# Top-1 expert routing in a four-stage transformer kernel: one-hot matmuls replaced by indexed DMAs through DRAM

### Which function is being tuned?

```python
S, E, C = 2048, 8, 256
gates = jax.nn.softmax(x @ wg, axis=-1)
mask1 = jax.nn.one_hot(jnp.argmax(gates, axis=-1), E)
locations1 = jnp.cumsum(mask1, axis=0) - 1.0
mask1 = mask1 * (locations1 < C)
gates1_s = jnp.sum(gates * mask1, axis=1)
loc_sc = jax.nn.one_hot(jnp.sum(locations1 * mask1, axis=1).astype(jnp.int32), C)
combine_weights = jnp.einsum('se,sc->sec', gates1_s[:, None] * mask1, loc_sc)
dispatch_mask = (combine_weights > 0).astype(x.dtype)
dispatched = jnp.einsum('sec,sm->ecm', dispatch_mask, x)
h = jax.nn.gelu(jnp.einsum('ecm,emf->ecf', dispatched, w1) + b1[:, None, :])
expert_out = jnp.einsum('ecf,efm->ecm', h, w2) + b2[:, None, :]
out = jnp.einsum('sec,ecm->sm', combine_weights, expert_out)
```

### Which lines change?

Both one-hot stages of a top-1 call go. DVE turns each token's slot into an integer index (dropped tokens get 4095, which lies beyond the bound of 2047 and is skipped). POOL clears a tile of zeros and SP stores it over a DRAM tensor of slot rows. POOL then issues 16 indirect DMAs, each of which writes the 128 normalised rows of a token tile to their slots. SP loads the slot rows back in four parts, and TensorE transposes them for the up projections. SP stores each expert's rows to a second DRAM tensor; when all eight are stored, POOL issues 16 indirect DMAs that fetch each token's row into the zeroed tile, and DVE adds them to x. The softmax's sum and reciprocal move behind the slots on DVE. Splitting into high and low parts, on ACT, POOL and DVE, goes too. The declarations of tiles and semaphores are cut from the diff.

```diff
--- before.py
+++ after.py
+    slot_rows = nc.dram_tensor(f"t1_slot_rows_{tag}", (S, M), F32, kind="Internal").ap()
+    expert_rows = nc.dram_tensor(f"t1_expert_rows_{tag}", (S, M), F32, kind="Internal").ap()
+    NOWHERE = 2 * S - 1
...
-        slot_iota = sb("t1_slot_iota", [P, S])
+        token_rows = sb("t1_token_rows", [P, NT, M])
...
+        def slots_of(rows, c):
+            return rows.rearrange("(t p) m -> p t m", p=P)[:, c * TPC:(c + 1) * TPC, :]
+        @block.sync
+        def _(sp):
+            sp.wait_ge(rows_zero, 1)
+            sp.dma_start(slot_rows.rearrange("(t p) m -> p t m", p=P), token_rows[:]).then_inc(slots_zero, 16)
+            sp.wait_ge(scattered, NT * 16)
+            for c in range(NCH):
+                sp.dma_start(xd[:, c * TPC:(c + 1) * TPC, :], slots_of(slot_rows, c)).then_inc(xd_loaded[c], 16)
+            for e in range(E):
+                sp.wait_ge(eo_ready, e + 1)
+                sp.dma_start(expert_rows.rearrange("(t p) m -> p t m", p=P)[:, 2 * e:2 * e + 2, :],
+                             eo[:, 2 * e:2 * e + 2, :]).then_inc(stored, 16)
         @block.gpsimd
         def _(pool):
-            for c in range(NCH):
-                rows = slice(c * TPC, (c + 1) * TPC)
-                pool.wait_ge(hi_ready, c + 1)
-                nc.gpsimd.tensor_tensor(xn_lo[:, rows, :], xn[:, rows, :], xn_hi[:, rows, :].bitcast(F32),
-                                        ALU.subtract).then_inc(lo_ready, 1)
+            nc.gpsimd.memset(token_rows[:], 0.0).then_inc(rows_zero, 1)
+            pool.wait_ge(slots_zero, 16)
             pool.wait_ge(slot_ready, 1)
-            nc.gpsimd.tensor_tensor(slot_diag[:], k.ident[:].unsqueeze(1).to_broadcast([P, NT, P]),
-                                    broadcast_last(slot_kept, P), ALU.mult).then_inc(diag_ready, 1)
+            for t in range(NT):
+                nc.gpsimd.indirect_dma_start(slot_rows[:, :], bass.IndirectOffsetOnAxis(slot_index[:, t:t + 1], 0),
+                                             xn[:, t, :], None, bounds_check=S - 1, oob_is_err=False)\
+                    .then_inc(scattered, 16)
+            pool.wait_ge(rows_zero, 1)
+            pool.wait_ge(stored, E * 16)
+            for t in range(NT):
+                nc.gpsimd.indirect_dma_start(token_rows[:, t, :], None, expert_rows[:, :],
+                                             bass.IndirectOffsetOnAxis(slot_index[:, t:t + 1], 0),
+                                             bounds_check=S - 1, oob_is_err=False).then_inc(returned[t // TPC], 16)
...
             nc.scalar.activation(ex[:], shifted[:], ACT.Exp).then_inc(ex_ready, 1)
             for c in range(NCH):
-                rows = slice(c * TPC, (c + 1) * TPC)
-                nc.scalar.activation(xn_hi[:, rows, :], xn[:, rows, :], ACT.Copy).then_inc(hi_ready, 1)
-            for c in range(NCH):
-                act.wait_ge(row_in_psum, c + 1)
-                nc.scalar.activation(slot_row[:, c * CH:(c + 1) * CH], ps[:, c, :], ACT.Copy).then_inc(row_ready, 1)
-            for c in range(NCH):
-                act.wait_ge(gathered, c + 1)
+                act.wait_ge(turned, c + 1)
                 nc.scalar.activation(xdT[:, c * CH:(c + 1) * CH], ps[:, 4 + c, :], ACT.Copy).then_inc(xd_ready, 1)
             act.wait_ge(k.t1_loaded, 64)
...
-            for c in range(NCH):
-                act.wait_ge(back, c + 1)
-                nc.scalar.activation(xdT[:, c * CH:(c + 1) * CH], ps[:, c, :], ACT.Copy).then_inc(back_ready, 1)
...
             dve.wait_ge(ex_ready, 1)
-            nc.vector.tensor_reduce(row_sum, ex[:], X_AXIS, ALU.add)
             link(nc.vector.tensor_reduce(best_ex, ex[:], X_AXIS, ALU.max))
-            nc.vector.reciprocal(r_sum, row_sum)
             link(nc.vector.tensor_tensor(score[:], ex[:], broadcast_last(best_ex, E), ALU.is_equal))
-            nc.vector.tensor_tensor(gate, best_ex, r_sum, ALU.mult)
             link(nc.vector.tensor_tensor(score[:], score[:], k.rank[:], ALU.mult))
             link(nc.vector.tensor_reduce(best_rank, score[:], X_AXIS, ALU.max))
-            nc.vector.tensor_scalar(half_gate, gate, 0.5, None, ALU.mult)
             link(nc.vector.tensor_tensor(mask[:, :, 1:NT + 1].rearrange("p e t -> p t e"), score[:],
                                          broadcast_last(best_rank, E), ALU.is_equal))
...
                                          mask[:].rearrange("p e t -> p (e t)"), 0.0, ALU.mult, ALU.add)\
                 .then_inc(mask_ready, 1)
             counts = ps[:, 1, 0:E * NT].rearrange("p (e t) -> p e t", e=E)
-            nc.vector.tensor_tensor(own_base[:], k.base_slot[:], mask[:, :, 1:NT + 1], ALU.mult)
+            link(nc.vector.tensor_tensor(own_base[:], k.base_slot[:], mask[:, :, 1:NT + 1], ALU.mult))
+            nc.vector.tensor_reduce(base_own, own_base[:].rearrange("p e t -> p t e"), X_AXIS, ALU.add)
             dve.wait_ge(counts_ready, 1)
             link(nc.vector.tensor_tensor(own[:], counts, mask[:, :, 1:NT + 1], ALU.mult))
-            nc.vector.tensor_reduce(base_own, own_base[:].rearrange("p e t -> p t e"), X_AXIS, ALU.add)
             link(nc.vector.tensor_reduce(cnt_own, own[:].rearrange("p e t -> p t e"), X_AXIS, ALU.add))
             nc.vector.tensor_scalar(keep, cnt_own, float(CAP), None, ALU.is_lt)
             link(nc.vector.tensor_tensor(slot, cnt_own, base_own, ALU.add))
-            link(nc.vector.scalar_tensor_tensor(out=slot, in0=slot, scalar=1.0, in1=keep, op0=ALU.add, op1=ALU.mult))
-            link(nc.vector.tensor_scalar(slot_kept, slot, -1.0, None, ALU.add))
-            nc.vector.sem_inc(slot_ready, 1)
-            for t in range(NT):
-                if t >= 2:
-                    dve.wait_ge(onehot_used, t - 1)
-                nc.vector.tensor_scalar(onehot[:, t % 2, :], slot_iota[:], slot_kept[:, t:t + 1], None,
-                                        ALU.is_equal).then_inc(onehot_ready, 1)
-            def expert_out(e):
+            link(nc.vector.scalar_tensor_tensor(out=slot, in0=slot, scalar=-float(NOWHERE), in1=keep, op0=ALU.add,
+                                                op1=ALU.mult))
+            nc.vector.tensor_scalar(slot_index[:], slot, float(NOWHERE), None, ALU.add).then_inc(slot_ready, 1)
+            link(nc.vector.tensor_reduce(row_sum, ex[:], X_AXIS, ALU.add))
+            link(nc.vector.reciprocal(r_sum, row_sum))
+            link(nc.vector.tensor_tensor(gate, best_ex, r_sum, ALU.mult))
+            link(nc.vector.tensor_scalar(half_gate, gate, 0.5, None, ALU.mult))
+            for e in range(E):
                 dve.wait_ge(down_done, e + 1)
                 rows = ps[:, 4 + e % 4, 0:2 * M].rearrange("p (t m) -> p t m", m=M)
-                exact = eo[:, 2 * e:2 * e + 2, :]
-                link(nc.vector.tensor_tensor(exact, rows, b2[:, e:e + 1, :].to_broadcast([P, 2, M]), ALU.add))
-                link(nc.vector.tensor_copy(eo_hi[:, 2 * e:2 * e + 2, :], exact))
-                nc.vector.tensor_tensor(eo_lo[:, 2 * e:2 * e + 2, :], exact,
-                                        eo_hi[:, 2 * e:2 * e + 2, :].bitcast(F32), ALU.subtract).then_inc(eo_ready, 1)
-            def onehot_back(n):
-                c, j = n // NT, n % NT
-                m = n - BACK
-                if m >= 0 and m % NT == NT - 1:
-                    dve.wait_ge(back, m // NT + 1)
-                elif m >= 0:
-                    dve.wait_ge(onehot_used, NT - 1 + (m + 1) - (m + 1) // NT)
-                nc.vector.tensor_scalar(onehot_at(n), slot_row[:, c * CH:(c + 1) * CH], k.slot_of_row[:, j:j + 1],
-                                        None, ALU.is_equal).then_inc(onehot_ready, 1)
-            def update(c):
-                dve.wait_ge(tokens_back, c + 1)
-                for i in range(TPC):
-                    t = c * TPC + i
+                nc.vector.tensor_tensor(eo[:, 2 * e:2 * e + 2, :], rows, b2[:, e:e + 1, :].to_broadcast([P, 2, M]),
+                                        ALU.add).then_inc(eo_ready, 1)
+            for c in range(NCH):
+                dve.wait_ge(returned[c], TPC * 16)
+                for t in range(c * TPC, (c + 1) * TPC):
                     last = nc.vector.scalar_tensor_tensor(
-                        out=k.x[:, t, :], in0=ps[:, 4 + c, i * P:(i + 1) * P], scalar=half_gate[:, t:t + 1],
+                        out=k.x[:, t, :], in0=token_rows[:, t, :], scalar=half_gate[:, t:t + 1],
                         in1=k.x[:, t, :], op0=ALU.mult, op1=ALU.add)
                 link(last)
                 for t in range(c * TPC, (c + 1) * TPC):
                     nc.vector.bn_stats(k.stats[:, t, :], k.x[:, t, :])
-            dve.wait_ge(row_ready, NCH)
-            dve.wait_ge(gathered, NCH)
-            for n in range(BACK):
-                onehot_back(n)
-            for e in range(E):
-                expert_out(e)
-            for n in range(BACK, NCH * NT):
-                onehot_back(n)
-                if n > NT and n % NT == NT - 2:
```

(75 more changed lines are left out.)

### What does the profiler show before the change?

One profiled execution on the slowest core, in us unless ns is written; L12 is line 12 of the kernel. 1 busy time (PEld: TensorE's weight loads), 2 busy tenths in 40 slices (PEclk: granted clock), 3 DMA queues, 4 the chain that ended last, 5 costly groups with the idle time before them and its releaser, 6 DMA issues. The chain is left out here.

```text
span 2076.3 us, 33452 instructions
## 1 busy us (share of the span) xinstructions
PE 1871.6 (90%) x14116; PEld 770.5 (37%) x14116; DVE 1179.1 (57%) x1672; ACT 1194.7 (58%) x1379; POOL 44.7 (2%) x43
## 2 busy tenths in 40 slices
PE   2988998998887598899999999999999999999968
PEld 1862222222222385633333333333333333333336
DVE  4582222222221657746666666666666666767776
ACT  1318999999998232365555555555555555555542
POOL 2002000000000200010000000000000000000000
PEclk7999999999999799999999999999999999999989
DMA  5000000000000002000000000000000000000000
GB/s 136 1 1 1 1 1 1 1 1 1 1 1 1 1 1 43 1 2 1 1 1 1 1 1 1 1 1 1 1 1 1 1 1 1 1 1 1 1 1 21
DMA packets 21067, 12.53 MB, mean 6 GB/s; under 512 B 10928, under 2 KB 18736, under 8 KB 20912
## 3 DMA queue, kind: packets, MB, share of 16 engines
q1 hardware_dynamic: 20912, 10.32, 2.0%
HBM read 9.27 MB, written 1.05 MB: 5 GB/s over the span
## 5 line engine op out<-in xcount | busy, mean ns | idle before, releaser
L1349 ACT ACTIVATE s_a_probs<-banks 128x1024 f32<-128x1024 f32 x512 | 524.1, 1024 | 436.0 <-PE banks L1447 436.0
L1474 PE MATMUL banks<-s_a_probs,s_a_values 64*64 64x512 f32 x4096 | 532.7, 591 | 21.1 <-DVE s_a_weighted L1390 21.1
L1447 PE MATMUL banks<-s_a_q_rows,s_a_k_rows 64*64 64x512 f32 x4096 | 539.0, 597 | 2.1 <-PEq L1172 1.8
L1417 DVE TENSOR_TENSOR s_a_part_sum<-s_a_probs,s_a_part_sum 128x1024 f32<-128x1024 f32 x384 | 450.6, 1219 | 118.6 <-ACT s_a_probs L1349 118.6
L948 ACT ACTIVATE s_a_probs<-banks 128x1024 f32<-128x1024 f32 x512 | 475.4, 1071 | 19.4 <-PE banks L1033 19.4
L1054 PE MATMUL banks<-s_a_probs,s_a_v_strip 128*32 128x512 f32 x2048 | 274.1, 607 | 0.3 <-ACT s_a_probs L948 0.3
L1474 PEld LDWEIGHTS banks<-s_a_probs,s_a_values 64*64 64x64 f32 x4096 | 153.5, 133 | 314.1 <-issue 265.4
L1447 PEld LDWEIGHTS banks<-s_a_q_rows,s_a_k_rows 64*64 64x64 f32 x4096 | 141.8, 132 | 279.6 <-issue 192.9
L1033 PE MATMUL banks<-s_a_q_rows,s_a_k_rows 32*128 32x512 f32 x1024 | 130.7, 498 | 59.5 <-ACT s_a_probs L948 48.2
L1394 DVE RECIPROCAL s_a_inverse<-banks 128x512 f32<-128x512 f32 x32 | 107.4, 3356 | 129.5 <-PE banks L1484 129.5
L1033 PEld LDWEIGHTS banks<-s_a_q_rows,s_a_k_rows 32*128 32x128 f32 x1024 | 49.2, 182 | 274.6 <-ACT s_a_probs L948 267.5
(11 more groups left out here) (354 smaller groups left out, 1591.7 us busy)
## 6 DMA issues: line engine op xcount, KB each, us to landing
t_w_all<-in_L_ffn_w_dram SPq DMA_DIRECT2D x1, 2048.0 KB, 9.2
x_tokens<-in_L_attn_x_dram SPq DMA_DIRECT2D x4, 256.0 KB, 3.9
t_w_all<-in_L_ffn_w_dram SPq DMA_DIRECT2D x2, 512.0 KB, 6.1
out_dram<-x_tokens SPq DMA_DIRECT2D x4, 256.0 KB, 2.3
t_b_all<-in_L_ffn_b_dram SPq DMA_DIRECT2D x1, 512.0 KB, 8.3
a_w_all<-in_L_attn_Wq_dram SPq DMA_DIRECT2D x1, 512.0 KB, 4.8
a_w_all<-in_L_attn_Wk_dram SPq DMA_DIRECT2D x1, 512.0 KB, 7.1
a_w_all<-in_L_attn_Wv_dram SPq DMA_DIRECT2D x1, 512.0 KB, 7.8
```

Of the source, the lines that this page charges most:

```text
L1349: nc.scalar.activation(probs[:, n % PROBS, :, :], ps[:, bank:bank + 2, :], ACT.Exp, scale=SCALE)\
L1417: nc.vector.tensor_tensor(part_sum[:, j % 2, :, :], probs[:, (it * NT + j) % PROBS, :, :], other, ALU.add)\
L1447: ins = nc.tensor.matmul(ps[half(c), bank, :], k_rows[half(s), par, kt * P + D * c:kt * P + D * (c + 1)], q_rows[half(s), it % 2, :], star ...
L1474: last = nc.tensor.matmul(ps[half(s), ACC + r, :], values[half(r), pair % 2, j, half(s)], probs[half(r), n % PROBS, s, :], start=(j == 0), ...
```

### What were the times without the change?

| | before |
|---|---|
| median of 3 runs | 2080.55 us (2079.91 to 2081.3) |
| the profiled execution: its time | 2078.01 us |
| the profiled execution: span of the trace | 2076.3 us |
| mean granted TensorE clock | 0.974 |
| PE matmul busy | 1871.6 us (90%) |
| DVE busy | 1179.1 us (57%) |
| ACT busy | 1194.7 us (58%) |
| POOL busy | 44.7 us (2%) |
| DMA moved | 12.53 MB |

### What did the forecast say?

The prediction took POOL's serial issue of 16 indirect DMAs each way to bound the two top-1 calls. Per call 10 saved forward plus 8 back less 3 for the clock gave 15 us, 30 in all: 2050 us, range 2022 to 2100.

### What happened to the run time?

Faster: a run takes 1.5% less time than it did.

| | before | after |
|---|---|---|
| median | 2080.3 us (2079.91 to 2081.3, 4 runs) | 2048.82 us (2047.77 to 2049.51, 4 runs) |
| ratio to before | | 0.9848, 95% interval 0.9833 to 0.9862 |
| the profiled execution: time, span | 2078.01, 2076.3 us | 2048.51, 2046.8 us |
| PE busy | 1871.6 us | 1754.1 us |
| DVE busy | 1179.1 us | 1061.5 us |

The kernel became 31.5 us faster. From the page of after, the utilization rows of the 40 slices: PE is now less busy in both calls, and the granted clock is lower there.

The account below looks back on a forecast made before the run.

Parts of the forecast that it names:

- The price of an indirect DMA: On POOL's serial queue: an estimated 1.3 us per indirect DMA of 128 rows, 21 us each way; break-even 1.8 us.
- The way back: From the last down projection to the next layernorm, per call: 29 us against 37, 8 saved.
- The way out: From slots to transposed rows, per call: 30 us against 38, and about 2 more from the slot chain; 10 saved.
- The slots: Slot chain of each top-1 call: about 2 us shorter because the gate's arithmetic leaves it.
- From the slots to the last copy of the transposed rows: Way to the experts: issue 21, landing 2.5, first chunk's load 3.9, turning and copying about 3; 30 us.
- The stretch that this replaces: First call before: slots known at 40.8 us, last gathered bank being copied from 78.8 us; 38 us.
- The zeros: Before the first indirect DMA: zeroing the slot rows should be done when the slots are; no time counted.
- The clock: TensorE idles twice per call, some 30 us each; experts and next stage may start at lower clock: 3 us back.
- the sum of 15 us per call: Net of each top-1 call: 10 saved forward, 8 saved back, 3 given back to the clock; 30 us in all.

### Why was the prediction right, and where its steps were not?

**The main cause.** The kernel became 31.5 us faster because in each of the two calls a loop of one-hot rows was replaced, in both directions, by 16 indirect DMAs that POOL issues 1.28 to 1.30 us apart, 20.5 us a direction. From the start of a call's block to its first Gelu the time fell from 51.3 to 43.4 us, from the end of the last Gelu to the next stage from 39.7 to 31.0 us, and the experts between rose by 1.6 us; that is 15 us per call. That both ways count was tried: with the way back alone returned to one-hot matmuls the kernel took 2069.2 us, between 2048.8 after and 2080.3 before. That the issue is the path was tried as well: with half of the indirect DMAs it took 2010.0 us, 38.9 us less for 32 DMAs, or 1.22 us each, while with all of them at half of their rows it took 2048.0 us.

**The price of an indirect DMA.** The prediction took 1.3 us of POOL for 128 rows, above the 0.43 us that SP spends on an ordinary one. This was an estimate that no row of the kernel before showed, and it held: 1.28 us out, 1.30 us back. That it came out so close was luck as much as judgement. It carried the forecast; a miss by half a microsecond would have turned the gain into nothing.

**The way back.** Predicted from the last down projection on: 29 us in place of 37, 8 saved. Measured from there: 28.3 us in place of 37.0 (103.28 to 131.56 us after, 108.68 to 145.70 before), 8.7 saved. The step held. What it replaced was not quite what it seemed, though: the doubled matmuls look like the cost, but with the low parts left out of the kernel before, the way back only fell from 39.7 to 37.4 us, since DVE needs 8.3 us for the comparisons, update and statistics of 512 tokens.

**The way out.** Predicted 10 us saved, measured 7.9 and 8.0. Two of its terms were mis-sized, in opposite directions.
- The slots: predicted 2 us earlier for the gate's arithmetic. From the block's start to the slots the first call went from 9.9 to 6.0 us, 3.9 saved. With the low parts left out of the kernel before, and the gate's arithmetic still in the chain, it took 6.7 us: so the gate's arithmetic was worth about 0.7 us, and 3.2 us came from a term that the prediction did not have. POOL's subtraction for the low parts ran at the same time and held up DVE's small instructions.
- From the slots to the last copy of the transposed rows: predicted 30 us, measured 36.1 us in the first call (37.71 to 73.81 us). Its parts were 2.8 us until the first indirect DMA (predicted nothing), 20.5 us of issue (predicted 21), 1.2 us until the loads began (2.5), 2.9 us for the first chunk (3.9), and 8.7 us of turning and copying (3). This last was the largest miss: two up projections of 5.2 us at a lowered clock stood ahead of the last two transpositions, and ACT waits for all four chunks before it loads the Gelu table. With all transpositions put first the kernel took 2038.1 us, 10.7 us less, the largest loss that the experiments found inside the change.
- The stretch that this replaces was taken as 38 us, which ends where ACT begins its last copies. With these copies of 2.06 us it is 40.1 us, and the miss of 6 us became one of 4 us. That was luck.

**The zeros.** The prediction took it that the slot rows would be zeroed when the slots are known, and counted nothing. They were not: the first indirect DMA came 2.8 us behind the slots in the first call and waited for that store (1.2 us in the second). But with the store moved ahead only 1.9 us of it went (0.3 us in the second call), the rest being POOL's start; and the move gave it back, as SP's queue then ended the layernorm's block 5.4 us later (0.7 us of it from a later start). That kernel took 2051.4 us.

**The clock.** Predicted 3 us per call given back at the experts' start and the next stage's. Measured: 1.6 us in the experts, another 1.6 us in the two up projections (5.23 us where they take 3.62 with the transpositions first; these count in the way out), and nothing in the next stage: the attention took 533.2 us before and 533.0 us after. Its first 16 transpositions took 3.73 us before, behind an idle time of 6.9 us and at a granted clock of 0.50, and 3.37 us after, behind 32.3 us: they had run at the lower clock already.

So the sum of 15 us per call was met at 15.0 and 15.3 us, with terms that were less close: in the first call the way out gave 2.1 us less than predicted (the slots 1.9 us more, what follows them 4.0 us less), the way back 0.7 us more, and the experts and the next stage lost 1.4 us less. The total is closer than its terms, because their errors cancelled.

**What the low parts had to do with it.** The kernel before with one pass in place of two took 2048.8 us, the time of the changed kernel. It is shorter than the DMAs on the way out (37.2 us against 43.4 us in the first call) and longer on the way back (37.4 us against 31.0). The DMAs thus win over exact one-hot routing in both directions, but over a single pass only on the way back. A kernel that mixes the two was not tried.

### What carries over to other kernels?

Price an indexed DMA by its issue on POOL, once for each instruction and hardly by its rows (1.2 us for 64 rows, 1.3 us for 128), and count the landing once per direction: then compare with the slower engine of the loop that it replaces, which may be the one that writes the one-hot rows and not the one that multiplies. When a loop is replaced by transfers, order what follows so that the last piece that the next engine waits for is not behind long work; here that order was worth a third as much as the whole change.

### What did the runs show of the hardware?

POOL and DVE hold each other up. While POOL subtracted (four instructions, 5.24 us in all), a DVE comparison of 128x128 took 1.30 us and a scan 0.97 us; in the kernel before without the low parts, where POOL does not subtract, the comparison took 0.23 us and the scan 0.44 us. And DVE's first one-hot row took 4.68 us beside a POOL multiplication of 3.61 us, where the others took 1.29. These are the rows of POOL and DVE in the second call of the kernel before:

```profile
694.84 5.24 POOL L364 TENSOR_TENSOR s_t_xn_lo_b<-s_t_xn_b,s_t_xn_hi_b 128x512 fp32r<-128x512 f32 x4 [13.99 <-ACT s_t_xn_hi_b L376]
702.67 3.61 POOL L367 TENSOR_TENSOR s_t_slot_diag_b<-ident,s_t_stat_b 128x2048 fp32r<-128x2048 f32 x1 [2.59 <-DVEq L438]
```

```profile
694.95 1.30 DVE L415 TENSOR_TENSOR s_t_score_b<-s_t_ex_b,s_t_stat_b 128x128 f32<-128x128 f32 x1
...
702.68 4.68 DVE L443 TENSOR_SCALAR s_t_onehot_b<-s_t_slot_iota_b,s_t_stat_b 128x2048 fp32r<-128x2048 f32 x1
```

The other way round, with the way back alone returned to one-hot matmuls, DVE wrote comparisons between 43.9 and 47.2 us while POOL issued: two indirect DMAs there took 1.25 and 1.20 us, where the ones after them took 0.97.

The 4.68 us are near the 3.61 and the 1.29 us one after the other. The Trainium skill, "SBUF — State Buffer", section "SBUF: two separate sides", says that the port pair that the two engines share is locked for a whole instruction and not split; the trace agrees nearly, with 4.68 us where 3.61 + 1.29 us are 4.90.

An indirect DMA of 64 KB landed 2.2 us (out) and 2.5 us (back) after its issue, in the median. The Trainium skill, "DMA: Bandwidth & Descriptors", section "Anatomy of one DMA — SWDGE (gpsimd) path", fits a DMA of this path as about 2.0 us and its bytes at 436 GB/s; an estimate from that is 2.15 us for 64 KB, and the trace agrees for the way out with 2.2 us. This latency overlaps from one DMA to the next; the 1.28 us of issue do not.

In the changed kernel TensorE's granted clock was 0.77 between 65 and 76 us, after an idle time of 29 us, and 0.68 between 76.7 and 82 us, after a further stop of 3.62 us. Both are mixtures of full speed (2.4 GHz) and 1.2 GHz: in windows of 1 to 2 us it was 0.50 from 65.1 to 69 us, 1.00 from 71 to 73.2 us, 0.50 again from 77.7 to 79.7 us behind the stop, and 1.00 from 80.7 us on. The 16 matmuls of the first down projection took 3.60 us, the next 16 took 1.95 us. With all transpositions ahead of the up projections the stop was 0.41 us, and the first 16 took 2.05 us.
